# Attention: the shift rows' turn for the first half of the heads, and the place of their transfer among the loads

## The chip, the cores and the metric

One core of a Trainium2 chip runs the whole program. The metric is the device time of one execution in microseconds, lower is better; several executions are timed, and one is taken with the hardware profiler.

## What is computed

Input x is 16 x 512 x 128 in fp32. Four layers follow, each as x + layernorm(layer(layernorm(x))): a linear state-space scan, an attention block with a mixture of four experts, a second (spectral) scan, and a SwiGLU. The change lies in the attention of the second layer:

```
q = _rms(heads(wq), qn_w)          # 16 heads of 8, T = 512
k = _rms(heads(wk), kn_w)
scores = jnp.einsum('bhqd,bhkd->bhqk', q, k) * HD ** (-0.5)
scores = jnp.where(causal[None, None], scores, -jnp.inf)
attn = jax.nn.softmax(scores, axis=-1)
ao = jnp.einsum('bhqk,bhkd->bhqd', attn, v)...  @ wo.T
```

## The kernel before, in words

The program runs in stages: first scan layer; q, k, v of all 16 batches, split into bf16 parts and stored in DRAM; attention batch by batch; experts; spectral layer and SwiGLU. This text is about the attention (`attention_layer`, from line 776).

**Work of one batch.** The 16 heads are 4 groups (g = 0 to 3) of 4. The first half (hf 0) of the heads is groups 0 and 1, the second half (hf 1) groups 2 and 3. A group has 6 steps (k = 0 to 5), so a place is written (g, k). At each place the kernel works on two batches at once: the *scores* of batch b, keys x queries (line 902), go through ScalarE's exponential (line 1013) and later through the value matmuls (line 963); the *maxima* of batch m = b + 1 are made ahead, by products (line 909), mask matmuls (line 922) and a VectorE reduction that writes minus the row maximum into `neg` (line 1039). So each row's shift for the softmax is known before its scores are made.

**Shift rows.** Once groups 0 and 1 (or 2 and 3) have their maxima, GpSimd splits the half's negated maxima into three bf16 parts, `nparts` (lines 1085 to 1099). TensorE turns them with four transposes (kind "shift", lines 988 to 995), ScalarE copies the result from PSUM to `shiftT` (kind "copy_shift", lines 1023 to 1027), and SP issues two DMAs that put it as rows 48 to 50 and 112 to 114 into Q (`shift` in `on_sync`, lines 847 to 852). K has ones in those rows, so the score matmul of batch m subtracts the maximum. Its first score of group 0 waits for the first half's transfer, that of group 2 for the second half's (lines 928, 929). The buffer `shiftT` is one for both halves: a copy waits until the other half's transfer before it has landed (line 1026).

**Order of work.** Every engine walks the same written order, `order_of_work` (line 723). At each (g, k) it yields score, then max, then max_odd, and behind each the entries of `IN_GROUP` and `IN_BATCH` (lines 715 to 720) that name that place. An entry of `IN_BATCH` is (group, step, part it follows, kind, half or 0, batches back). At (3, 0) stand, in this order, shift, turn (of outT, group pair 0), copy_shift, add and project; at (1, 0) the same for the other half; at (2, 0) turn_all. "copy" of outT stands at (1, 5) and in the same way at (2, 5) behind the scores of groups 3 and 1 (line 715).

**Banks.** Three PSUM banks form a ring for score pairs (each place takes two, even and odd), shift and turn_all; four banks form a ring for max pairs, project and turn (lines 738 to 749). A bank is given out in the order of work, and its next user waits for the reader of the one before (`wait_for_bank`, lines 870 to 886): for a score the exponential, for a shift the copy to `shiftT`, for a max the reduction.

**Loads.** Q and K are double buffered by batch. `load_heads` (line 477) loads one half of one batch for both parities of heads, 12 DMAs: for each parity three for Q and three for K, of 96, 64 and 32 KB. SP issues in program order from one queue (lines 854 to 864): in batch b, when group 1's scores are done, the first half's loads of batch b + 2; then the first half's shift of b + 1, when its copy is done; when all scores of b are done, the second half's loads; the second half's shift; the values of b + 2. The maxima of (0, 0) and (2, 0) wait until all 12 DMAs of their half have landed (line 943).

Of the kernel before, what the change touches and what calls it, by code (L numbers as in the profile page):

```python
# [476 lines left out]
def load_heads(nc, sp, attn, stack, b, p, hf, parities=range(2)):  # L477

    pairs = slice(4 * hf, 4 * hf + 4)
    for par in parities:  # L480

        src = stack[bass.ds(b, 1), :, :, par * 64:par * 64 + 64, :].rearrange("a c k (d r) n -> (a c) k d r n", r=PAIRS)
        slot = 0
        for c in range(3):
            rows = slice(par * 64 + slot * HD, par * 64 + (slot + 3 - c) * HD)
            sp.dma_start(attn["Q"][rows, p, pairs, :],
                         src[c:c + 1, 0, :, pairs, :].to_broadcast([3 - c, HD, 4, T])).then_inc(attn["stacked"][p][hf], 16)
            sp.dma_start(attn["K"][rows, p, pairs, :],
                         src[0:3 - c, 1, :, pairs, :]).then_inc(attn["stacked"][p][hf], 16)
            slot += 3 - c  # L490


def load_values(nc, sp, attn, values, b, p):
    sp.dma_start(attn["V"][:, p, :, :, :].rearrange("p t n c -> p (t n c)"),
                 values[bass.ds(b, 1), :, :].rearrange("a p n -> (a p) n")).then_inc(attn["v_in"][p], 16)
# [5 lines left out]
def qkv_layer(nc, io, X, XL, const, ident, minus_half, bank, sb, sem, scratch, w, attn, lent, handed):  # L501
# [163 lines left out]
    def on_tensor(pe):  # L665
# [23 lines left out]
        def means(i, p):  # L689
# [26 lines left out]
            (1, 3, "max", "values", 3), (1, 5, "score", "copy", 0), (2, 0, "max_odd", "invert", 0),  # L716
            (2, 0, "max_odd", "divide", 0), (2, 0, "max_odd", "turn", 0)]
IN_BATCH = [(1, 0, "max", "copy_shift", 1, 1), (1, 0, "max", "shift", 1, 1), (2, 0, "max", "turn_all", 0, 1),
            (2, 0, "max_odd", "copy_all", 0, 1), (3, 0, "max", "shift", 0, 0), (3, 0, "max_odd", "copy_shift", 0, 0),
            (3, 0, "max_odd", "add", 0, 1), (3, 0, "max_odd", "project", 0, 1)]  # L720


# [53 lines left out]
def attention_layer(nc, io, X, XL, const, ident, minus_half, bank, sb, sem, scratch, w, attn, lent, handed):  # L776


    stack, values = scratch
# [56 lines left out]
            around(b, b % 2)  # L836

    def on_sync(sp):
        def load(b, p, hf):
            sp.wait_ge(score_ready, (b - 2) * SCORES + (hf + 1) * SCORES // 2)  # L840
            load_heads(nc, sp, attn, stack, b, p, hf)

        def load_v(b, p):
            sp.wait_ge(pv_done, (b - 1) * n_pv)
            load_values(nc, sp, attn, values, b, p)

        def shift(m, p, hf):

            sp.wait_ge(shift_copied, 2 * m + hf + 1)
            for par in range(2):  # L850
                sp.dma_start(Q[64 * par + ROWS:64 * par + SHIFTED, p, 4 * hf:4 * hf + 4, :],
                             shiftT[12 * par:12 * par + 12, :]).then_inc(shift_in[hf], 16)

        shift(0, 0, 0)
        shift(0, 0, 1)
        with sp.Fori(0, B // 2 - 1) as i:
            for p in range(2):
                load(2 * i + p + 2, p, 0)
                shift(2 * i + p + 1, 1 - p, 0)
                load(2 * i + p + 2, p, 1)  # L860
                shift(2 * i + p + 1, 1 - p, 1)
                load_v(2 * i + p + 2, p)
        shift(B - 1, 1, 0)
        shift(B - 1, 1, 1)
# [207 lines left out]
    def on_gpsimd(pool):  # L1072
# [28 lines left out]
        run(pool, step)  # L1101

    return on_sync, on_vector, on_gpsimd, on_scalar, on_tensor


# [1061 lines left out]
```

## Time and profile before

| | us |
|---|---|
| median of 3 runs | 1460.78 |
| lowest, highest | 1458.37, 1469.99 |
| the profiled execution | 1457.32 |
| span of the profiled execution, first to last instruction | 1455.6 |
| mean granted TensorE clock | 0.911 |

The profiled execution is one of the kernel's runs and has its own time; the span inside it is 1.7 us shorter, for what lies around the instructions. Attention lies between about 250 and 750 us of the span. One batch takes some 30 us, a group 6.5 to 8. Engines in the rows: PE is TensorE's matmuls, PEld its weight loads, DVE VectorE, ACT ScalarE, POOL GpSimd, SPq SyncE's queue. A bracket or an arrow "<-" names what ended an idle time.

### The profile page before, as it was taken

To read this page: it belongs to the slowest core of one execution; us is meant where nothing else is said; L and a number is where in the kernel's file an instruction comes from. 1 tells how busy PE (TensorE), PEld (TensorE's weight loads), DVE (VectorE), ACT (ScalarE), POOL (GpSimd) and SP (SyncE) were. 2 spreads that over 40 slices of the span, in tenths; PEclk is the share of its full clock that TensorE was granted. 3 is DMA by queue.
4 is the path that set the end of the run, shared out by engine and by line. 5 is a ranking of instruction groups with operands and counts; after the bars stand their busy time and mean duration, and the time that the engine had idled before them with its cause. 6 is when DMAs were issued, how large, how long until landed. Compare 5 with 4: busy or idle time off the path is not lost. (4 is left out here: it accounts for less than half of the span.)

```text
span 1455.6 us, 34644 instructions
## 1 busy us (share of the span) xinstructions
PE 1215.6 (84%) x10376; PEld 793.8 (55%) x10376; DVE 1141.7 (78%) x3626; ACT 930.9 (64%) x1847; POOL 631.9 (43%) x842
## 2 busy tenths in 40 slices
PE   5857675999999999999969999999999475247996
PEld 3533332454455455544427888888888222036885
DVE  6878767888898998888726888888877769895773
ACT  7857673777777787877755555565655672066663
POOL 5777753343433444434332223223222630086764
PEclk9989985899999999999988999999999685558999
DMA  8004552022221222221100000000000000000111
GB/s 221 2 25 159 193 199 79 32 69 74 67 69 60 66 68 72 71 63 60 35 1 1 1 1 1 0 0 0 0 1 1 1 1 1 0 1 1 37 32 49
DMA packets 49425, 66.02 MB, mean 45 GB/s; under 512 B 6452, under 2 KB 38967, under 8 KB 49335
## 3 DMA queue, kind: packets, MB, share of 16 engines
q1 hardware_dynamic: 49334, 64.94, 13.9%
q8 instruction: 42, 0.69, 0.2%
q14 instruction: 49, 0.39, 0.1%
HBM read 40.28 MB, written 23.86 MB: 44 GB/s over the span
## 5 line engine op out<-in xcount | busy, mean ns | idle before, releaser
L1039 DVE TENSOR_REDUCE a_neg<-bank 128x1 f32<-128x512 f32 (+3 forms) x768 | 409.9, 595 | 56.4 <-PE bank L922 46.1
L902 PE MATMUL bank<-Q,K 51*128 51x256 bf16 (+3 forms) x1024 | 171.0, 306 | 14.4 <-DMA Q<-a_shiftT 11.9
L909 PE MATMUL bank<-K,Q 48*128 48x512 bf16 (+3 forms) x1024 | 166.0, 313 | 18.3 <-DVE bank L1032 9.7
L922 PE MATMUL bank<-maskb,identb 64*128 64x128 bf16 x2048 | 147.4, 223 | 0.0
L922 PEld LDWEIGHTS bank<-maskb,identb 64*128 64x128 bf16 x2048 | 114.0, 99 | 36.7 <-issue 5.9
L1313 ACT ACTIVATE e_G<-bank 128x512 f32<-128x512 f32 x112 | 65.4, 598 | 73.6 <-PE bank L1268 73.6
L902 PEld LDWEIGHTS bank<-Q,K 51*128 51x128 bf16 x1024 | 53.9, 94 | 106.1 <-issue 23.6
L909 PEld LDWEIGHTS bank<-K,Q 48*128 48x128 bf16 x1024 | 56.8, 95 | 83.9 <-DVE a_neg L1039 48.8
L1348 POOL TENSOR_TENSOR X<-X,e_z 128x512 f32<-128x512 f32 (+1 forms) x16 | 24.6, 1539 | 163.2 <-DVE e_z L1466 163.2
L1283 PEld LDWEIGHTS bank<-down,e_H 128*128 128x128 f32 x768 | 93.1, 191 | 4.0
L1283 PE MATMUL bank<-down,e_H 128*128 128x96 f32 x768 | 92.1, 273 | 0.0
L1013 ACT ACTIVATE q_rest<-bank 128x384 f32<-128x384 f32 (+1 forms) x192 | 73.7, 458 | 26.8 <-PE bank L902 26.7
L1013 ACT ACTIVATE q_sq<-bank 128x512 f32<-128x512 f32 x128 | 69.5, 594 | 30.9 <-PE bank L902 30.8
L1013 ACT ACTIVATE q_qn<-bank 128x512 f32<-128x512 f32 x128 | 69.5, 594 | 28.6 <-PE bank L902 28.6
L1013 ACT ACTIVATE q_parts<-bank 128x384 f32<-128x384 f32 (+1 forms) x192 | 74.9, 474 | 5.9 <-PE bank L902 5.9
L165 DVE TENSOR_TENSOR e_G_part<-e_G,e_G_part 128x512 fp32r<-128x512 f32 x80 | 68.8, 874 | 12.6 <-ACT e_G_part L1315 9.9
L1451 DVE SCALAR_TENSOR_TENSOR XL<-bank,e_wts,XL 128x96 f32<-128x96 f32 (+1 forms) x256 | 63.4, 311 | 10.1 <-PE bank L1283 5.8
L1338 POOL TENSOR_TENSOR e_pr<-e_euler,e_part 128x16 f32<-128x16 f32 x16 | 46.4, 2901 | 38.3 <-DVE e_part L1403 38.3
L1313 ACT ACTIVATE e_H<-bank 128x512 f32<-128x512 f32 x64 | 34.8, 596 | 36.9 <-PE bank L1268 36.9
L1587 ACT ACTIVATE s_A<-bank 128x512 f32<-128x512 f32 x48 | 28.7, 598 | 45.4 <-PE bank L1620 45.3
L1081 POOL TENSOR_SCALAR_AFFINE_SELECT q_hT<-q_hT 128x512 f32<-128x512 f32 x32 | 20.3, 634 | 83.2 <-ACT q_hT L1013 83.2
L1859 POOL TENSOR_TENSOR s_rstd<-s_ve,minus_half 128x8 f32<-128x8 f32 x8 | 13.4, 1679 | 98.2 <-DVE s_ve L1816 98.1
(310 smaller groups left out, 3253.2 us busy)
## 6 DMA issues: line engine op xcount, KB each, us to landing
qk_parts<-q_parts SPq DMA_DIRECT2D x16, 768.0 KB, 4.1
v_ones<-q_v SPq DMA_DIRECT2D x16, 432.0 KB, 5.0
V<-v_ones SPq DMA_DIRECT2D x16, 432.0 KB, 5.5
Q<-qk_parts SPq DMA_DIRECT2D x64, 96.0 KB
K<-qk_parts SPq DMA_DIRECT2D x64, 96.0 KB
X<-in_x SPq DMA_DIRECT2D x8, 512.0 KB, 6.9
Q<-qk_parts SPq DMA_DIRECT2D x64, 64.0 KB
K<-qk_parts SPq DMA_DIRECT2D x64, 64.0 KB
```

What stands on the lines that cost most here:

```text
L165: return ops.tensor_tensor(dst, src, high.bitcast(F32), ALU.subtract)
L902: return nc.tensor.matmul(bank_of(("score", g, 2 * k + x, 0))[:, at:at + wide], K[rows, p, h // 2, kt * P:(kt + 1) * P], Q[rows, p, h // 2 ...
L909: return nc.tensor.matmul(bank_of(("max", g, 2 * k + x, 0))[:, at:at + wide], Q[rows, mp, h // 2, qt * P:(qt + 1) * P], K[rows, mp, h // 2 ...
L922: return nc.tensor.matmul(bank_of(("max", g, 2 * k + x, 0))[:, at:at + P], identb[rows, n, :], maskb[rows, n, :], start=False, stop=(n == 1))
L1013: nc.scalar.activation(E[g % 2][kt][:, heads[0]:heads[-1] + 1:2, :], bank_of(("score", g, 2 * k + x, 0))[:, 0:len(heads) * wide].rearrange ...
L1039: nc.vector.tensor_reduce(out=neg[:, 1 - p, qt, x, pair:pair + nh], in_=bank_of(("max", g, 2 * k + x, 0))[:, 0:nh * wide].rearrange("p (h ...
L1283: last = nc.tensor.matmul(out_bank[n_out % 2][:, t * WIDE:(t + 1) * WIDE], hid[MOE_LAST[e]][:, k, t * P:(t + 1) * P], down[:, e, k, :], st ...
L1313: last = nc.scalar.activation(dst[:, c, :], up_banks[n % 2][c][:, :], ACT.Silu if name == "e1a" else ACT.Gelu)
L1338: nc.gpsimd.tensor_tensor(pr[:, :, :].rearrange("p t e -> p (t e)"), euler[:, :], part[:, :, :].rearrange("p t e -> p (t e)"), ALU.pow).th ...
L1348: nc.gpsimd.tensor_tensor(tiles(X, b), tiles(X, b), z[:, p, :, :], ALU.add).then_inc(added, 1)
L1451: last = nc.vector.scalar_tensor_tensor(acc, out_bank[n_out % 2][:, t * WIDE:(t + 1) * WIDE], wts[:, t, e:e + 1], acc, ALU.mult, ALU.add)
L1587: nc.scalar.activation(silu[:, (p + c) % 2, :], gate_bank[(p + c) % 2][:, :], ACT.Silu).then_inc(silu_ready, 1)
```

## The change

The first half's shift entries move from place (3, 0) to place (2, 4) in the order of work. In SP's program the first half's load is issued in two parts, and the shift of the first half stands between them.

```diff
@@ -716,7 +716,7 @@
 IN_BATCH = [(1, 0, "max", "copy_shift", 1, 1), (1, 0, "max", "shift", 1, 1), (2, 0, "max", "turn_all", 0, 1),
-            (2, 0, "max_odd", "copy_all", 0, 1), (3, 0, "max", "shift", 0, 0), (3, 0, "max_odd", "copy_shift", 0, 0),
+            (2, 0, "max_odd", "copy_all", 0, 1), (2, 4, "max", "shift", 0, 0), (2, 4, "max_odd", "copy_shift", 0, 0),
             (3, 0, "max_odd", "add", 0, 1), (3, 0, "max_odd", "project", 0, 1)]
@@ -836,9 +836,9 @@
     def on_sync(sp):
-        def load(b, p, hf):
+        def load(b, p, hf, parity):
             sp.wait_ge(score_ready, (b - 2) * SCORES + (hf + 1) * SCORES // 2)
-            load_heads(nc, sp, attn, stack, b, p, hf)
+            load_heads(nc, sp, attn, stack, b, p, hf, (parity,))
@@ -855,9 +855,11 @@
             for p in range(2):
-                load(2 * i + p + 2, p, 0)
+                load(2 * i + p + 2, p, 0, 0)
                 shift(2 * i + p + 1, 1 - p, 0)
-                load(2 * i + p + 2, p, 1)
+                load(2 * i + p + 2, p, 0, 1)
+                load(2 * i + p + 2, p, 1, 0)
+                load(2 * i + p + 2, p, 1, 1)
                 shift(2 * i + p + 1, 1 - p, 1)
                 load_v(2 * i + p + 2, p)
```

## Rows read from the trace of the kernel before

**Rows 1.** The page's first part: busy us, share of the span, instructions.
```profile
PE 1215.6 (84%) x10376; PEld 793.8 (55%) x10376; DVE 1141.7 (78%) x3626; ACT 930.9 (64%) x1847; POOL 631.9 (43%) x842
```
**Rows 2.** Stretches: us; busy PE, PEld, DVE, ACT, POOL; clock; DMA share, GB/s.
```profile
520.00:550.00 30.00, 28.58 (x404) 14.77 (x402) 26.86 (x54) 23.24 (x51) 12.52 (x28) 1.00 0.21 69
```
**Rows 3.** Groups of instructions, 255 to 735 us: busy, mean ns, idle before.
```profile
L1039 DVE TENSOR_REDUCE a_neg<-bank 128x1 f32<-128x384 f32 x241 | 122.7, 551 | 30.0 <-PE bank L922 29.3
...
L902 PE MATMUL bank<-Q,K 51*128 51x384 bf16 x249 | 68.4, 333 | 13.2 <-DMA Q<-a_shiftT 11.9 <-ACT q_parts L1013 0.3 <-ACT q_qn L1013 0.2
```
**Rows 4.** Timeline of SP's queue, one batch: start, us, what, count.
```profile
503.34 0.77 SPq L486 DMA_DIRECT2D Q<-qk_parts  x1
...
512.36 1.60 SPq L851 DMA_DIRECT2D Q<-a_shiftT  x2
...
517.74 0.81 SPq L486 DMA_DIRECT2D Q<-qk_parts  x1
...
522.20 0.76 SPq L486 DMA_DIRECT2D Q<-qk_parts  x1
...
527.62 1.59 SPq L851 DMA_DIRECT2D Q<-a_shiftT  x2
```
**Rows 5.** Timeline of TensorE at the start of group 2.
```profile
518.48 0.47 PE L902 MATMUL bank<-Q,K 51*128 51x384 bf16 x2 [0.48 <-DMA Q<-a_shiftT]
```
**Rows 6.** Timeline of TensorE from (2, 5) to the scores of (3, 1).
```profile
524.65 0.62 PE L902 MATMUL bank<-Q,K 51*128 51x384 bf16 x2
525.03 0.36 PE L909 MATMUL bank<-K,Q 48*128 48x256 bf16 x2
...
525.69 0.47 PE L909 MATMUL bank<-K,Q 48*128 48x512 bf16 x2
...
526.20 0.61 PE L993 MATMUL bank<-const,a_nparts 128*24 128x128 f32 x4
526.64 0.60 PE L971 MATMUL bank<-const,q_parts 128*128 128x128 f32 x4
...
528.13 0.39 PE L902 MATMUL bank<-Q,K 51*128 51x256 bf16 x4
```
**Rows 7.** The same stretch: timelines of GpSimd, of TensorE's weight loads, of ScalarE.
```profile
520.93 0.24 POOL L1098 TENSOR_TENSOR a_nparts<-a_nr,a_nb 128x32 f32<-128x32 f32 x1
...
524.94 0.09 PEld L902 LDWEIGHTS bank<-Q,K 51*128 51x128 bf16 x1 [0.25 <-ACT q_rest L1013]
...
524.79 0.38 ACT L1013 ACTIVATE q_rest<-bank 128x256 f32<-128x256 f32 x1
525.05 0.50 ACT L1013 ACTIVATE q_rest<-bank 128x384 f32<-128x384 f32 x1
...
525.79 0.63 ACT L1019 ACTIVATE q_parts<-bank 128x512 f32<-128x512 f32 x1
526.27 0.54 ACT L1013 ACTIVATE q_parts<-bank 128x384 f32<-128x384 f32 x1
...
527.01 0.58 ACT L1027 ACTIVATE a_shiftT<-bank 24x512 bf16<-24x512 f32 x1
```
**Rows 8.** The same stretch: timeline of VectorE.
```profile
525.72 0.69 DVE L1039 TENSOR_REDUCE a_neg<-bank 128x2 f32<-128x512 f32 x1
...
526.92 0.68 DVE L1039 TENSOR_REDUCE a_neg<-bank 128x1 f32<-128x512 f32 x1
...
529.92 0.56 DVE L1039 TENSOR_REDUCE a_neg<-bank 128x1 f32<-128x384 f32 x1 [0.46 <-PE bank L922]
```
**Rows 9.** Short stretches; the last two numbers are DMA share and GB/s.
```profile
519.00:519.50 0.50, 0.50 (x9) 0.40 (x6) 0.50 (x2) 0.50 (x2) 0.00 (x0) 1.00 0.26 25
...
528.50:531.00 2.50, 2.50 (x32) 0.74 (x30) 2.03 (x6) 1.95 (x4) 0.63 (x1) 1.00 0.14 54
...
532.00:533.50 1.50, 1.50 (x37) 0.94 (x31) 1.39 (x4) 1.31 (x5) 0.64 (x1) 1.00 0.00 0
```
**Rows 10.** Timeline of TensorE: the first products of the next batch's (0, 0).
```profile
534.12 0.39 PE L909 MATMUL bank<-K,Q 48*128 48x512 bf16 x2
```

## The prediction

> **What bounds the kernel now.** The page comes first: TensorE is busy for 84% of the span and VectorE for 78% [rows 1], but that is a mean over five stages, and the change touches one. So the second view is the table by stretches. In 30 us of attention TensorE is busy for 28.6, VectorE for 26.9, ScalarE for 23.2, GpSimd for 12.5, at a granted clock of 1.00 (its upper level, 2.4 GHz) [rows 2]. Two engines are nearly full and feed each other: VectorE reduces a score bank as soon as TensorE delivers it, and has four banks to lag behind. The third view, the groups of instructions over all of attention, says who waits: before the 384-wide reductions VectorE sat idle for 29.3 us until TensorE's mask matmuls, and TensorE 11.9 us before 384-wide score matmuls until the shift transfer landed [rows 3]. Neither engine is covered by the other, so a pause of TensorE moves the end wherever VectorE is not behind.
>
> Fourth, the timelines of one batch, that of 503 to 534 us. SP issues the second half's loads from 503.34, its shift transfer at 512.36, the first half's loads from 517.74 (second parity from 522.20), its shift transfer at 527.62 [rows 4]. The only wait for a transfer is at 518.48, for 0.48 us [rows 5]: that is the first score of group 2, so it waits for the rows of the SECOND half. All 11 such waits of the timeline stand there. The first half's rows are issued at 527.62, the DMA engines are empty by 532.0 [rows 9], and the next batch needs them at 533.8, just before the 534.12 of [rows 10]. The transfer that the change hurries is not late now.
>
> **The change, part by part.** (1) It adds and removes no instruction. Four transposes, one ScalarE copy and two DMAs move, in 15 batches that have both scores and maxima.
>
> (2) The turn leaves (3, 0). There TensorE goes from shift (526.20) to turn (526.64), projection and score (528.13) with no pause [rows 6], and VectorE runs dry behind it, 0.46 us before its reduction at 529.92 [rows 8]. Taking the transposes out is worth 526.64 - 526.20 = 0.44 us, if nothing fills it.
>
> (3) The turn enters (2, 4), behind the mask matmuls that end the step, at 524.65. Its input is ready (the last GpSimd operation on it starts at 520.93 [rows 7]); so TensorE doesn't wait for it. It holds TensorE from 524.65 to 525.09 and is complete at 525.26 (0.61 after its start, as at 526.20 [rows 6]).
>
> (4) What moves with it is its place in the ring of three score banks, and in ScalarE's order. I walk it in the times of this batch, with 0.05 us from an end to what it releases, as between the exponential that ends at 524.89 and the weight load at 524.94 that it released [rows 7]. New ring order: shift after the pair of (2, 4), then the pair of (2, 5), then the pair of (3, 0).
> - Scores of (2, 5): their banks are those of (2, 4)'s exponentials, the second of which starts at 524.79 and takes 0.38, ending at 525.17 [rows 7]. Both scores can start at 525.17, with masks done about 0.2 later than now, so the reduction at 525.72 [rows 8] slips by about 0.2. TensorE is free again at about 525.70.
> - ScalarE: the shift copy now precedes (2, 5)'s exponentials. It starts at 525.30 (turn complete) and takes 0.58; the next starts 0.48 after it (the spacing from 525.79 to 526.27): 525.78 in place of 525.05. So (2, 5)'s first exponential ends at 525.78 + 0.50 = 526.28, and the copy of outT starts 0.74 after it, as now (525.05 to 525.79), at 526.52, and ends at 527.15 [rows 7].
> - Score (3, 0), even: its bank is now the one the shift used, free when the copy ends at 525.88: it starts at 525.93. Score (3, 0), odd: its bank waits for that exponential, 526.28: it starts at 526.33. The products follow 0.08 later (now 525.69), at 526.41, and TensorE's next step, now at 526.20, at 526.93 [rows 6]. VectorE wants that bank at 526.92 plus its 0.2: covered.
> - Turn of outT, now at 526.64: ready at 526.93, but outT is ready only at 527.15 + 0.05: it starts at 527.20, which is 0.55 later. From there projection, scores, values and the maxima follow back to back as now [rows 6], and the reduction at 529.92 was already waiting for them [rows 8]: it slips by 0.55.
>
> So the 0.44 us won in (3, 0) is spent, and 0.55 more, by 0.99 us of new waiting, of which 0.23 is for the shift copy, 0.40 for the exponential behind it, 0.27 for outT, the rest at (2, 5). Bounds: from below -0.44 (nothing refills the hole), from above +0.99 (the hole is no gain, since VectorE alone sets the pace). I take +0.55, because each link has a row. It isn't won back in group 3: VectorE has its waits on TensorE there too [rows 3]. Sum: 15 x 0.55 = 8.3 us.
>
> (5) The loads. SP may issue the shift only after the copy, at 525.9, for 1.60 us [rows 4]; everything behind it in SP's program waits, and that is the second parity's six loads. They start at 527.7 in place of 522.20, and their issue (522.20 to 526.4 now) ends at 532.0, before the next batch's loads are due, so no later load is issued late. When do they land? Two parities now take from 517.74 to about 532.0; data flow from 519.0. From 528.5 to 531.0 the DMA share is 0.14 of 16 engines at 54 GB/s, long after the last load was issued: two engines drain a backlog [rows 9]. One parity needs half of 519.0 to 532.0, 6.5 us less some for the shift, say 6.4, after 1.25 us from first issue to data. It lands at 527.7 + 1.25 + 6.4 = 535.35. The maxima of the next batch need it at 534.12 [rows 10], plus the 0.55 slip: 534.67. A new wait of 0.7 us at (0, 0), in the 14 batches with loads. If VectorE then has work, or the second half's transfer is late anyway (11 batches: it hangs on the end of the batch, not on group 0), it costs nothing; bound from above 14 x 0.7 = 9.8, from below 0. I take it in the 3 batches without that wait, less 0.2 of slack: 1.5 us.
>
> What rule and row say of those two engines: the share of 0.14 is about 2.2 engines. The Trainium skill (DMA: Bandwidth & Descriptors, section on why a DMA increments its semaphore by 16) states that a DMA runs on the largest number of engines up to 16 that divides the slowest dimension of both sides; the trace agrees with few. It also gives some 27 GiB/s for an engine, so with 136 KB on each of the two busiest a parity would be an estimated 4.8 us and land at 533.8, before it is needed; by the page the sum would lack the 1.5 us, by the trace's drain it has them.
>
> Total: 8.3 + 1.5 = 9.8, on the profiled execution's own 1457.3 us (span 1455.6): 1467.1. The median of the runs shown, 1460.8, stands 3.5 above that execution (they spread to 1470.0), which the range takes in.
>
> **Rivals.** *Nothing shows* (1457, 20%): new pauses fall where the other engine is behind, old and new slips cancel. For it: TensorE's busy shares hide many small waits; against it: VectorE's 0.46 at 529.92 says that it isn't behind there. *The other side: the burst shrinks* (1450.7, 12%): the shift's 0.44 us leaves the back-to-back run in (3, 0), where VectorE starves, and the ring doesn't pinch: 15 x 0.44 = 6.6 us. It decides if ScalarE does the copy without pushing the exponentials of (2, 5) at all; the row speaks against it (0.48 us for such a copy, with no pause ahead of the next). With it the second half's wait might vanish as well, -11.9 more: 1438 (4%). *The late parity counts in full* (1475, 14%): 8.3 + 14 x 0.7 = 18.1; for it: the second half's loads queue behind the first's on the same two engines; against: they are issued at 534.3 at the earliest, when that backlog is nearly gone.
>
> **How the numbers follow.** Forecast 50%, rivals 20, 12, 4 and 14. The likeliest gives 1467. The range, 1450 to 1477, leaves out the 4% case and the tails of the last. A measurement of this kernel tells about 1% (14.6 us) from no change. Faster by over 1% needs the vanished wait: 4%. Slower by over 1% is the late parity and a tail of the forecast: 18%. Within 1%: 78%.
>
> **What would show it.** Right: TensorE's turn at about 6.2 us after group 2's first score, complete long before it is needed; the score of (3, 0) waits for the shift copy or ScalarE; the idle time of VectorE before 384-wide reductions grows by some 0.5 us a batch; maxima's first products wait for a transfer of K or Q; the 11 waits for the shift remain, all in group 2. Wrong: the idle before 384-wide reductions shrinks, or the waits for the shift go (then they did hang on the first half's queue), or group 3 is no longer than now.

## The result and the profile after

| | before | after |
|---|---|---|
| median, us | 1461.8 (1458.4 to 1470.0, 4 runs) | 1482.1 (1476.1 to 1482.3, 4 runs) |
| ratio, 95% interval | | 1.0139 (1.0107 to 1.0171) |
| profiled execution, span | 1457.3, 1455.6 | 1482.0, 1480.3 |

The change costs 20 us. The direction and the places were forecast; the size forecast was half of that, and the time is outside the range. In the changed kernel, and in the runs built from it, the lines after 858 stand 2 further down.

The groups of instructions of the changed kernel between 255 and 755 us (busy, mean ns, idle before and its releasers) answer to [rows 3]:
```profile
L1041 DVE TENSOR_REDUCE a_neg<-bank 128x1 f32<-128x384 f32 x242 | 123.1, 550 | 34.1 <-PE bank L924 33.5
...
L904 PE MATMUL bank<-Q,K 51*128 51x384 bf16 x246 | 66.0, 334 | 3.3 <-DMA Q<-a_shiftT 1.7 <-ACT q_sq L1015 0.2
...
L911 PE MATMUL bank<-K,Q 48*128 48x512 bf16 x240 | 52.1, 397 | 20.0 <-DMA K<-qk_parts 19.9
```
The waits for the shift transfer have nearly gone, from 11.9 to 1.7 us. A new one stands at the products: 19.9 us for the loads of Q and K, 14 times, once in each batch with loads, 1.4 us each.

One batch of the changed kernel, timeline of SP's queue (answers to [rows 4]):
```profile
539.36 1.58 SPq L851 DMA_DIRECT2D Q<-a_shiftT  x2
541.14 0.77 SPq L486 DMA_DIRECT2D Q<-qk_parts  x1
...
545.10 0.30 SPq L488 DMA_DIRECT2D K<-qk_parts  x1
```
and of TensorE at (3, 0) and at the next (0, 0) (answers to [rows 6, 10]):
```profile
540.69 0.65 PE L973 MATMUL bank<-const,q_parts 128*128 128x128 f32 x4 [0.26 <-ACT q_parts L1021]
...
547.94 0.33 PE L904 MATMUL bank<-Q,K 51*128 51x384 bf16 x1
550.30 0.61 PE L911 MATMUL bank<-K,Q 48*128 48x512 bf16 x2 [2.02 <-DMA K<-qk_parts]
```
The second parity's loads are issued from 541.14, as soon as the shift is out, and release TensorE at 550.30: 9.2 us after their first issue, where 7.65 was forecast. This batch has the longest of the 14 waits; over all 14 the loads take 8.1 to 9.2 us, on average 8.7. The matmul behind the pause takes 0.61 us for two, where 0.39 is usual: it runs at half clock, TensorE's lower level. The stretches around two such waits of nearly the same length (last columns: granted clock, DMA share, GB/s), with TensorE's products of (0, 0) and its next shift turn, at (1, 0), for the same two batches:
```profile
322.00:330.00 8.00, 7.22 (x107) 3.82 (x108) 6.78 (x14) 5.74 (x14) 4.10 (x11) 1.00 0.23 70
...
389.30:392.60 3.30, 3.30 (x26) 0.94 (x22) 2.46 (x5) 1.51 (x3) 0.64 (x1) 0.50 0.25 77
```
```profile
322.78 0.39 PE L911 MATMUL bank<-K,Q 48*128 48x512 bf16 x2 [1.23 <-DMA K<-qk_parts]
...
329.51 0.61 PE L995 MATMUL bank<-const,a_nparts 128*24 128x128 f32 x4
...
387.89 0.39 PE L911 MATMUL bank<-K,Q 48*128 48x512 bf16 x2 [1.30 <-DMA K<-qk_parts]
...
396.19 0.61 PE L995 MATMUL bank<-const,a_nparts 128*24 128x128 f32 x4
```
After the wait of 1.23 us the clock stays at 1.00 (2.4 GHz) and the turn follows after 329.51 - 322.78 = 6.73 us. After that of 1.30 it is 0.50 (1.2 GHz) for 3.3 us, and the turn follows after 8.30: 1.6 us more for the same work. Seven of the changed kernel's 14 waits, of 1.3 to 2.0 us, are followed by such a stretch. The Trainium skill (TensorE: Matmul & The Clock Gate, Part 1) names these two levels; the trace agrees.

Half clock isn't new with the change. In the kernel before it stands behind one of the 11 waits for the shift rows, at the start of group 2 of the third batch, and in the 15th batch behind a pause of 1.85 us released by "issue", that is, by nothing that the profile shows. The first of these, TensorE's timeline and the stretch around it:
```profile
333.03 0.44 PE L902 MATMUL bank<-Q,K 51*128 51x384 bf16 x2 [1.55 <-DMA Q<-a_shiftT]
```
```profile
330.00:345.00 15.00, 13.45 (x167) 7.32 (x166) 10.90 (x23) 9.65 (x23) 5.69 (x13) 0.89 0.24 74
```
That group 2 takes 8.51 us where 7.0 is usual.

The time from the first score of a group to the next group's (of the last one, to its last scores), summed over the 16 batches of each trace, says where 22.4 of the 24.7 us between the two spans are:

| us, 16 batches | group 0 | group 1 | group 2 | group 3 |
|---|---|---|---|---|
| before | 110.0 | 135.8 | 112.8 | 133.4 |
| after | 135.9 | 122.8 | 119.4 | 136.3 |
| difference | +25.9 | -13.0 | +6.6 | +2.9 |

Group 0 has the new waits and the half clock behind them, group 1 has lost the wait for the second half's shift at its end, group 2 has got the turn (and lost the 1.5 us of half clock shown). In a single undisturbed batch group 2 grew from 7.00 to 7.54, group 3 by 0.10; 1.8 of group 3's sum lie in the last batch, at the stage's end.

### The profile page after: what moved, and what is told of

It reads as the page before. It is cut to its first block and busy times, and to the rows that moved or that the text cites. A ratio compares the mean times of both kernels' runs of the same rounds, so it can differ in the third digit from the quotient of the medians.

```text
span 1480.3 us, 34645 instructions
## 1 busy us (share of the span) xinstructions
PE 1225.2 (83%) x10376; PEld 794.1 (54%) x10376; DVE 1142.7 (77%) x3626; ACT 932.2 (63%) x1847; POOL 633.8 (43%) x842
## 5 line engine op out<-in xcount | busy, mean ns | idle before, releaser
L911 PE MATMUL bank<-K,Q 48*128 48x512 bf16 (+3 forms) x1024 | 166.7, 317 | 38.8 <-DMA K<-qk_parts 19.9
L904 PE MATMUL bank<-Q,K 51*128 51x256 bf16 (+3 forms) x1024 | 167.3, 309 | 5.2 <-DMA Q<-a_shiftT 1.7
L694 PE MATMUL bank<-q_sq,const 128*128 128x512 f32 x64 | 39.9, 756 | 21.3 <-ACT q_sq L642 21.3
```

Of the source, the lines that this page charges most:

```text
L694: last = nc.tensor.matmul(mean_bank[n][:, :], headmean, sq[:, p, n, :], start=True, stop=True)
L904: return nc.tensor.matmul(bank_of(("score", g, 2 * k + x, 0))[:, at:at + wide], K[rows, p, h // 2, kt * P:(kt + 1) * P], Q[rows, p, h // 2 ...
L911: return nc.tensor.matmul(bank_of(("max", g, 2 * k + x, 0))[:, at:at + wide], Q[rows, mp, h // 2, qt * P:(qt + 1) * P], K[rows, mp, h // 2 ...
```

## The experiments

From here on, theory L: the parity held behind the shift lands too late. Theory R: the turn's new place in the score ring and in ScalarE's order is the loss. Theory C: half clock follows the pause and is a price of its own.

**The turn alone** (label e1_turn_only): the entries at (2, 4), SP's program as before.
```diff
-  (3, 0, "max", "shift", 0, 0), (3, 0, "max_odd", "copy_shift", 0, 0),
+  (2, 4, "max", "shift", 0, 0), (2, 4, "max_odd", "copy_shift", 0, 0),
```


> Only the order of work is changed (turn and copy at (2, 4)); SP issues both parities of the first half's loads and then the shift, as before. Theory L (the second parity, held behind the shift, lands too late): the order alone costs what group 2 and 3 grew by, 15 x 0.6 = 9 us: 1471, no wait for a transfer of K at (0, 0), no fall of the clock there, group 0 as before at 6.6 us, the second half's waits for the shift still there. Rival R (the place in the ring is the whole loss): as the changed kernel, about 1482.

Measured: ratio 1.0062 (1.0039 to 1.0086), 9 us on 1457.0, with an interval of 6 to 13. The chief waits for transfers in its table of waits (us, times, longest):
```profile
PE bank L902 <- DMA Q<-a_shiftT: 11.5, 12, 2.1
```
No wait for K, the shift's waits as before, group 0 at 6.6 us, group 2 at 7.53; but behind two of the waits for the shift, of 1.24 and 2.09 us, stands half clock, and these two group 2s take 9.05. The turn's term of the sum holds (8.3 forecast), and R is not the whole loss.

**SP's order alone** (e2_sp_only): the changed kernel with the turn back at (3, 0).
```diff
-  (2, 4, "max", "shift", 0, 0), (2, 4, "max_odd", "copy_shift", 0, 0),
+  (3, 0, "max", "shift", 0, 0), (3, 0, "max_odd", "copy_shift", 0, 0),
```


> Only SP's order is changed (shift between the parities); the turn stays at (3, 0). Theory L: the copy is done at 527.6 of the batch shown, so the second parity is issued from 529.4 and lands some 8.7 us later, at 538.1, where the maxima want it at 534.1: a wait of about 4 us in each of 14 batches, group 0 at 10 us or more, 1500 to 1540. Group 2 back at 7.0 us. Rival R: as before, about 1462.

Measured: ratio 1.0358 (1.0326 to 1.0389), 1509.0 us. Its table of waits:
```profile
PE bank L911 <- DMA K<-qk_parts: 48.3, 14, 4.2
```
Group 0 takes 11.0 to 13.3 us, a stretch at half clock follows every one of the 14 waits, group 2 is back at 6.99. The split of the loads does the harm, and the earlier turn in the change softens it: a wait of 3.5 us a batch instead of 1.4. Here the second parity lands 8.5 us after its first issue, on average, though the next half's loads are issued during 3.3 of them, against 2.0 in the changed kernel. So those later loads don't seem to be what makes it land late.

**TensorE kept at work, first try** (e3_filler):
```diff
+                if k == 0 and g == 0 and not (isinstance(b, int) and b < 0):
+                    for slot in last_users([("max", g, 2 * k, 0), ("max", g, 2 * k + 1, 0)], around[0]):
+                        wait_for_bank(slot, *around)
+                    for _ in range(8):
+                        nc.tensor.matmul(bank_of(("max", g, 2 * k, 0))[:, 0:T], K[0:ROWS, p, 0, 0:P], Q[0:ROWS, p, 0, 0:T], start=True, stop=True)
```


> The changed kernel with eight more 512-wide matmuls (1.7 us of work) that TensorE does at (0, 0) ahead of its wait for the loads; their result is overwritten. Theory C (the wait costs most because TensorE, left idle, comes back at half clock): the granted clock stays at 1.00 in group 0, which takes 7.5 to 8.3 us in every batch and never 9.3 or more; 1466 to 1474. Rival (the clock falls for another reason, or the late landing alone is the loss): group 0 of 9.3 us and more stays in about seven batches, and the filler costs on top where the wait is short: 1482 to 1490.

Measured: ratio 1.0354 (1.0323 to 1.0384), 1510.0 us. Neither theory had this. Its timeline of TensorE, and the stretch after it:
```profile
389.92 0.62 PE L904 MATMUL bank<-Q,K 51*128 51x384 bf16 x2 [3.36 <-issue]
```
```profile
390.00:400.00 10.00, 10.00 (x52) 3.11 (x54) 3.60 (x6) 3.05 (x6) 0.64 (x1) 0.50 0.20 66
```
Pauses of 3.3 to 3.6 us, released by nothing but issue, at the end of the 4th, 6th, 8th, 10th and 12th batch, where TensorE's loop (two batches long) jumps back, and half clock behind each, up to the whole of the 10 us shown. The page's queue of instructions, 42 packets in the kernels before and after, has here
```profile
q8 instruction: 87, 1.43, 0.4%
```
So the longer loop body most likely has to be fetched again each time; that link is argued from these two rows. The run says nothing on the price of the waits, but it is a second kind of pause with half clock behind it.

**Second try** (e9_filler2): the same place, two fp32 matmuls.
```diff
+                    for _ in range(2):
+                        nc.tensor.matmul(bank_of(("max", g, 2 * k, 0))[:, 0:T], ident, const[:, 0:T], start=True, stop=True)
```


> The filler again with two fp32 matmuls (1.7 us together) in place of eight bf16 ones, so that the loop body grows little and the 3.4 us pauses of instruction issue at the end of a batch don't return. Theory C (half clock follows a pause of TensorE of over 1 us): no stretch at half clock in group 0, group 0 at 7.9 to 8.3 us in every batch, 1466 to 1476. Rival: half clock comes all the same in some seven batches: 1482 or more.

Measured: ratio 1.0121 (1.0095 to 1.0147), 1480.0 us. Its stretches (granted clock third from the end):
```profile
280.00:440.00 160.00, 157.57 (x2077) 79.08 (x2076) 137.81 (x276) 121.54 (x267) 63.71 (x142) 1.00 0.21 66
440.00:600.00 160.00, 158.22 (x2079) 80.28 (x2076) 137.57 (x275) 121.45 (x265) 63.35 (x140) 1.00 0.21 65
600.00:700.00 100.00, 98.72 (x1293) 50.84 (x1295) 86.46 (x174) 75.58 (x167) 39.46 (x87) 1.00 0.20 63
700.00:715.00 15.00, 11.69 (x110) 4.39 (x103) 6.86 (x14) 6.42 (x14) 3.80 (x10) 0.77 0.22 66
```
From 280 to 700 us no half clock, and group 0 at 8.31 in nearly every batch: as C says. In the changed kernel those batches run from 7.05 to 11.3 and mean 8.7, so the filler saves 0.33 us in each of 13. The time was expected lower by 6 us or more and isn't: the filler also costs its 1.7 us where no wait was (group 0 of the first batch, where the two matmuls ran at half clock and took 3.2 us, is 2.4 us longer), and one pause of 3.31 us at 705, released by issue and with half clock behind it, makes group 0 of the 15th batch 14.2 us long. The mechanism holds; as a cure it is worth nothing.

**The turn at (2, 2)** (e7_turn22): the changed kernel with
```diff
-  (2, 4, "max", "shift", 0, 0), (2, 4, "max_odd", "copy_shift", 0, 0),
+  (2, 2, "max", "shift", 0, 0), (2, 2, "max_odd", "copy_shift", 0, 0),
```


> The changed kernel with turn and copy at (2, 2) in place of (2, 4), SP's order as changed. Theory L: the copy is done 3 us sooner, the second parity is issued at about 524.5 and lands by 533.2, before it is wanted: the waits for K at (0, 0) go; group 2 at 7.0 to 7.2 us if the ring pinches only where it meets outT and narrow steps: 1455 to 1464. Rival R (an extra user of the score ring in group 2 costs 0.55 us wherever it stands): group 2 at 7.5 us, 1468 to 1472.

Measured: ratio 1.0062 (1.0037 to 1.0087), 1463.9 us. No wait for K is left, as L says: a turn two steps sooner makes SP's order harmless. Group 2 still takes 7.51 where it is undisturbed, which was R's number; the forecast that group 2 would shrink was wrong. The scores of (3, 0) don't wait for the shift copy here, as they do in the changed kernel, so that wait isn't what makes group 2 longer. Group 3 takes 8.32, as it did before with four transposes more in it. The profiled execution took 1472.1 us, 8 above the median of the eight. In it, half clock follows four of the 12 waits for the shift (of 1.2 to 1.4 us), and each of these group 2s takes 9.05 to 9.23. One of them, at 654.75 to 656:
```profile
650.00:660.00 10.00, 8.59 (x102) 3.90 (x95) 6.41 (x13) 5.82 (x13) 3.79 (x10) 0.83 0.31 95
```
That is 6 us of the 8; whether the quicker executions had fewer such stretches isn't shown, for they were not profiled.

Why the hole at (3, 0) is worth nothing stands in its timelines, of TensorE and of its weight loads, at the turn of outT:
```profile
409.14 0.65 PE L973 MATMUL bank<-const,q_parts 128*128 128x128 f32 x4 [0.28 <-ACT q_parts L1021]
...
409.13 0.42 PEld L973 LDWEIGHTS bank<-const,q_parts 128*128 128x128 f32 x4 [0.45 <-DVE a_neg L1041]
```
The turn comes to its place sooner and waits there 0.45 us for VectorE to free its bank, or for outT. The transposes had stood in a wait.

**One transpose in place of four** (e10_turn24_one): the turn alone, at (2, 4), and
```diff
-                for t in range(NT):
+                for t in range(NT if g == 1 else 1):
```


> Order of work as changed, SP as before (as the run with the turn alone), but of the first half's four transposes only one is made: three quarters of the shift rows are left out, so the output is not the reference's. Ring place, copy and transfer stay. Theory R (the score ring and ScalarE's order make the loss): group 2 stays at 7.5 us. Rival P (TensorE's own time for the transposes makes it): group 2 falls by 3 x 0.11 = 0.33 us to 7.2.

Measured, in a single run: 1466.0 us, which says nothing within the spread of the others, so the groups decide. Group 2 takes 7.25 where it took 7.53: 0.28 of the possible 0.33 go with the three transposes. That is rival P of the expectation, and not R. Of the 0.53 that group 2 grew by, an estimated 0.37 (four thirds of 0.28) is TensorE's own time for four transposes, and some 0.15 is ring and copy.

**Loads in pieces of 8 rows** (e4_rows8): the kernel before, and
```diff
+            for n in range(3 - c):
+                rows = slice(par * 64 + (slot + n) * HD, par * 64 + (slot + n + 1) * HD)
+                sp.dma_start(attn["Q"][rows, p, pairs, :], src[c:c + 1, 0, :, pairs, :]).then_inc(attn["stacked"][p][hf], 16)
+                sp.dma_start(attn["K"][rows, p, pairs, :], src[n:n + 1, 1, :, pairs, :]).then_inc(attn["stacked"][p][hf], 16)
```
with the count that the maxima wait for doubled.

> The kernel before, with each load of 96 or 64 KB cut into pieces of 8 rows and 32 KB, 24 DMAs for a half in place of 12. If the loads are late because a DMA of 24 or 16 rows runs on two or three engines (the drain at a share of 0.14), pieces of 8 rows spread over eight, the backlog is gone by 2 us after the last issue, and the second half's shift lands before group 2: its waits (12 us) go, group 1 falls from 8.7 to 7.6 us or less, 1440 to 1450. Rival: SP's issue is the limit (24 issues at 0.4 us are 9.6 us, no less than now), or the engines share the same data path: 1457 or more.

Measured: ratio 0.9810 (0.9784 to 0.9836), 1435.6 us, faster than both kernels. Its timeline of SP's queue around the last issues of a half that began at 504.09, and three stretches of the same half:
```profile
513.82 0.28 SPq L488 DMA_DIRECT2D K<-qk_parts  x1
514.25 1.53 SPq L850 DMA_DIRECT2D Q<-a_shiftT  x2
```
```profile
507.00:514.00 7.00, 7.00 (x104) 4.53 (x98) 6.57 (x13) 5.35 (x13) 2.96 (x6) 1.00 0.38 75
514.00:516.50 2.50, 2.50 (x34) 0.79 (x30) 2.00 (x7) 1.84 (x4) 0.64 (x1) 1.00 0.38 47
516.50:519.00 2.50, 2.50 (x47) 1.31 (x45) 2.39 (x6) 1.98 (x6) 0.58 (x1) 1.00 0.02 2
```
The same stretch of the same half in the kernel before:
```profile
507.00:514.00 7.00, 7.00 (x100) 3.73 (x94) 6.71 (x15) 5.91 (x15) 2.95 (x5) 1.00 0.22 75
```
SP issues for 10.0 us in place of 8.6, and while it does the data come no faster: 75 GB/s in both. What differs is that they come over an estimated six engines (0.38 of 16) in place of three or four (0.22), and that nothing is left over: all is landed 2.3 us after the shift's first issue, where in the kernel before the shift issued at 512.36 released TensorE only at 518.48, after 6.1 us. The run changes the rows of a load, its size and the broadcast source all at once, so which of them clears the backlog isn't shown. No wait for a transfer stands in its timeline of attention, group 1 sums to 119.6 us in place of 135.8, and no half clock stands between 262 and 715 us, so groups 0 and 2 lose the 3.3 us that it had cost. The first batch's scores also start 3.1 us sooner. These cover the 21.6 us between the two profiled spans. Its reductions wait less too:
```profile
L1038 DVE TENSOR_REDUCE a_neg<-bank 128x1 f32<-128x384 f32 x240 | 121.8, 549 | 18.6 <-PE bank L921 18.0
```

**The change on top of it** (e5_after_rows8): the changed kernel with the same pieces.

> The changed kernel with the same pieces of 8 rows. Theory L: with the backlog gone the second parity lands about 2 us after its last issue, near the moment it is wanted: waits for K at (0, 0) fall from 1.4 us a batch to 0.5 or none and half clock goes with them; what is left of the change is the turn's 9 us over the kernel before with 8-row pieces: 1449 to 1460. Rival (SP's wait for the copy is the loss, whatever the engines do): within 5 us of the changed kernel, 1475 or more.

Measured: ratio 0.9888 (0.9857 to 0.9920), 1445.3 us, 9.7 above the run before, which is the turn's price again. The waits for K sum to 1.1 us in the matmuls' row. L holds: with a short queue the same SP order costs nothing.

## Why the prediction was wrong in size

**What bounds it, and which transfer is late: right.** The first half's transfer was in time, and hurrying it gained nothing in any run. (What VectorE reduces are the banks of the maxima's products; the prediction's "score bank" is a slip.)

**Steps 2 to 4, the turn: the sum right by luck, its parts not.** Forecast 8.3 us, measured 9 alone and 9.7 on top of the 8-row loads. I credited the hole at (3, 0) with 0.44 us and charged 0.99 of new waiting. Shown: the hole is worth nothing, because the turn of outT would have waited there anyway (0.45 us in the run at (2, 2)), and what is paid is the transposes' own time in group 2, about 0.4 us, plus 0.15 of ring and copy. The two errors cancelled. The walk through the banks itself was close: the turn of outT was forecast 8.72 us after group 2's first score and came at 8.83.

**Step 5, the loads: the step that failed.** It reads "A new wait of 0.7 us at (0, 0)" and "I take it in the 3 batches without that wait, less 0.2 of slack: 1.5 us". The change less the turn alone is 1.0139 - 1.0062 = 0.0077, or 11 us, and by the two intervals anything from 5 to 17; between the two profiled spans it is 1480.3 - 1466.0 = 14.3. The step's terms against the trace:
- The wait is 1.4 us a batch, not 0.7. The issue was timed right: forecast 9.2 us after group 2's first score, found 9.2. The landing was not: the parity lands on average 8.7 us after its first issue (8.1 to 9.2) where I took half of a two-parity drain, 7.65. The slip of the need was right: forecast 0.55, found 0.6. The prediction's estimate from the Trainium skill's 27 GiB/s for an engine (DMA: Bandwidth & Descriptors), with no wait at all, was further off.
- That the second half's late transfer would absorb it was right: its waits fell from 11.9 to 1.7 us and group 1 by 13.0. But 0.7 fits into a wait that averages 1.1, and 1.4 does not: 19.9 us of new waits, less the 0.2 of slack in each and less 13.0, leave 4 us.
- The half clock was in no term, though the trace of the kernel before has it behind a wait of 1.55 us. In the 13 batches from the second to the 14th group 0 grew by 26.8 us. Their waits, 18.3 less 0.2 of slack each, are 15.7 of it; 11.1 remain for the six stretches at half clock among them, which are 1.6 us each, as in the pair of batches shown, and twice that where it lasted 6.8 us.

With 9 for the turn, 4 for the waits and 11 for the clock the sum is 24. The table by groups has 22.4: against the 24 stand the half clock and the issue pause that the kernel before had and the changed one doesn't, and for it 1.8 us at the stage's end. The other 2.3 us of the spans' 24.7 lie outside the groups, and no run accounts for them.

**The rivals.** The late parity counted in full (1475, 14%) came nearest, but not for its reason: it has 14 waits of 0.7 with none absorbed, and found are waits twice as long, of which two thirds were absorbed, and half clock, which it lacks. The burst that shrinks was excluded by the run at (2, 2). Of the marks named for the profile, three came true: the turn 6.2 us after group 2's first score, the scores of (3, 0) waiting for the shift copy and ScalarE, the first products waiting for K. VectorE's idle time before 384-wide reductions grew by 4.1 us, or 0.27 a batch, half of what was named. And the 11 waits for the shift did not remain, which the prediction had named as a sign of being wrong, that they hang on the first half's queue. They hang on the end of the batch all the same: with the turn alone they all stay (12 there), and they go where group 0 takes longer than they did.

**Left open.** Why one parity alone takes some 7.4 us from first data to last (8.7, less the 1.25 from first issue to data) where two behind each other took 13: no run changed the number of rows without changing the number of DMAs. And not every pause is followed by half clock; one of 1.89 us in the changed kernel was not. What decides it, no run shows.

## What to carry to other kernels

A transfer that nobody waits for needs no hurry; and putting it ahead in an in-order queue, behind a semaphore, delays all that stood behind it, so price the landing of those first. When loads land late, look at how many DMA engines they keep busy before reordering them: 24 small loads, with some six engines busy and no backlog, beat 12 larger ones, with three or four busy and two in the drain, by 28 us. A hole in a busy engine's timeline is worth only what the next instruction there doesn't wait for.

## What the runs showed of the hardware

- A pause of TensorE of 1.2 to 2.1 us in an otherwise full stretch can bring half clock, for 3.3 us or more from about its end or up to 1.8 us later. It did after 7 of the changed kernel's 14 waits for K; after 1 of 11 waits for the shift in the kernel before, 2 of 12 with the turn alone, 4 of 12 with it at (2, 2), 3 of 13 with one transpose; and in 14 of 14 where the pauses were 3.0 to 4.2 us (SP's order alone). Each stretch of 3.3 us costs 1.5 to 1.6 us. In the changed kernel it cost 11 us where the waits themselves, 19.9, were two thirds absorbed.
- Sixteen more matmuls in a loop of two batches brought a pause of 3.4 us at the jump back and doubled the instruction queue's packets (42 to 87); four longer ones brought none there and no more packets, but the pause by issue behind the loop's end, 1.85 us in the kernel before, was 3.31.
- SP issues a load of 32 KB on 8 rows in 0.28 us and one of 96 KB on 24 rows in 0.76, so cutting one into three costs SP little: a half of 24 loads took it 10.0 us, one of 12 took 8.6.
